# Attention's first steps with loads ordered by need, its last two steps and the FFN weight turning in a new order

## The chip, the cores and the metric

The kernel runs on one core of one Trainium2 chip. The metric is the device time of one execution in microseconds (us). One execution of the kernel before was also recorded by the profiler; every duration below comes from that recording.

## The reference, cut to what matters

Input x is 32 batches of 750 rows of 256 features. Three stages follow each other.

```python
x_out = conv1(x) * sigmoid(adp * conv2(x))                 # stride 2, 12 taps: 375 rows per batch
h = silu(layernorm(x_out) * gamma + beta)                  # tower
q, k, v = l2norm(xn @ Wq + bq), l2norm(xn @ Wk + bk), xn @ Wv + bv     # xn = layernorm(h), 16 heads of 16
out = ((q @ k.T) / n ** sigmoid(m)) @ v                    # per head and batch, no softmax
h = h + out @ Wo + bo                                      # attention
h = h + ffn(layernorm(h))                                  # 256 -> 768 -> 256, 4-bit weights in blocks of 32,
                                                           # activations quantised by the maximum over ALL tokens
```

The attention has no softmax, so the kernel computes q @ (k.T @ v) with the small matrix k.T v first. The quantisation scale of the FFN's input is the maximum over all 32 batches: no FFN product can start before the last batch has gone through attention.

## The kernel before, in words

One program, three blocks: convolution tower, attention, FFN (gate and up products, then down). The engines run their own instruction lists and meet at semaphores; each list is written out by hand. The tower works on batch s and finishes the epilogue of batch s-1 beside it, so at its end the epilogue of batch 31 is left over for attention's lists: `take_last` (L476-483, DVE sums the last two convolution components), `sigmoid_gate` (L372, ACT), `gate_norm` and `scale_rows` (L497-513, DVE), `sigmoid_z` (L376, ACT), `silu_norm` (L515-520, DVE, after which row tile h of batch 31 can be stored), `inv_std` (L416-421, POOL) and `shift` (L495, DVE).

**Loads at the first border.** SP waits until the first convolution half has run for the last batch, then `prep.load` (L128-138) issues nine DMAs: the three QKV weights, m, Wo, three biases for q, k, v and bo, all on one semaphore `consts_in`. Then come the normalised rows' sources h of batches 0 to 2 (L719-721, two DMAs each), the FFN weights for the quantiser (L723) and the store of h of batch 31 (L724). ACT (L141), POOL (L824), DVE (L869) and PE (L962) all wait for the nine. On ACT follow the sigmoid of m (L142), the copy of the QKV weights into their high part (L143), the layernorm of batches 0 and 1 (`normalise`, L765) and `sigmoid_gate`. DVE's list is: low part of the weights (L147, needs L143), then `take_last` of batch 31, then a wait for POOL's head masks (L166 to L172, which start from the sigmoid of m), then attention's steps.

**Attention's steps** (L705, s = 0 to 35). Step s works on up to five batches: turn xn of batch s (PE L968 into bank XNT, ACT L773 and DVE L875 split it into high and low parts xnT), QKV products of batch s-1 (PE L980, 36 matmuls), MWO = masked k.T v times Wo of batch s-3 (PE L1010, ACT L794 copies it to m_wo), turn the normalised h2 of batch s-4 (`xn3`: PE L968, ACT L801, DVE L930 takes its maximum), turn q (PE L968, ACT L811) and form k.T v (PE L1035, DVE L914) of batch s-2, and the query product, att = q times m_wo, of batch s-3 (PE L1047). After it DVE adds the residual and takes the row statistics (L938 to L946), POOL makes scale and shift (L844 to L850), and ACT normalises (L782) for step s+1. DVE also evicts q, k, v of batch s-1 (L891, L894, L907), reduces the squares (L902) and makes inverse norms (L920 to L926); POOL multiplies them in (L838) and adds bo to h (L830).

**The FFN weights.** `WeightQuantiser` runs one stage s at the end of attention's steps 0 to 5 on DVE and POOL: stages 0 to 2 find the block scales on DVE (L209 reduction, L212 tensor_scalar, L214), stages 1 to 3 divide on POOL (L231), stages 2 to 4 round on DVE (L224) and 3 to 5 multiply back on DVE (L218). `ffn_weights` then turns the weights on PE (L1093) in 11 groups over three banks; ACT copies the high part (L1100), DVE the low (L1105). Groups 0 to 5 stand in step 34 ahead of PE's turn of xn3, groups 6 to 10 in step 35.

**The last border.** Steps 33 to 35 have no new batch. In the lists of before, the query product stands last in PE's step, the copy of MWO stands behind `xn3` on ACT, and the residual stands last on DVE. Step 34 on SP also loads the first four tiles of FFN rows (L738). After the last maximum, DVE and POOL reduce it over all lanes (L955, L860) and the FFN block begins (L1440; first product PE L1527).

## Time and profile before

| | us |
|---|---|
| median of 3 runs | 2231.93 (2230.64 to 2235.68) |
| the profiled execution, its own time | 2229.87 |
| its span, first to last instruction | 2228.1 |
| PE busy over the span | 2147.9 (96%) |
| DVE, ACT, POOL busy | 1729.9, 968.5, 844.4 |
| convolution products end, attention's first turn begins | 928.9, 930.7 |
| QKV products of batch 3 begin | 983.0 |
| last full step of attention ends on PE | 1362.8 |
| first FFN product begins | 1405.1 |

The span is what the views divide; 1.77 us of the execution's time lie outside it. PE is the engine whose idle time costs; the busy shares of the others are averages over three stages with different limits. In a row of windows, the last three numbers are the granted clock (1.00 is 2.4 GHz, 0.50 is 1.2 GHz), the share of the DMA engines' time and GB/s. Times are us from the span's start; a timeline row is start, duration, engine, line, operation, output and inputs, count, and in brackets the idle time before and its releaser.

### The profile page before, as it was taken

The page shows a single profiled execution, that of the slowest core. Times are in us where ns is not written, and L with a number is a line of the kernel's source. Part 1 is how long each engine was busy: PE and PEld are TensorE (multiplying, and loading weights), DVE is VectorE, ACT ScalarE, POOL GpSimd, SP SyncE. Part 2 cuts the span into 40 slices and gives each one's busy share as a digit, 9 for nine tenths or more (in the row PEclk, how much of TensorE's full clock was granted, in tenths as well). Part 3 has the DMA queues.
Part 4 walks back from the last instruction along what each step waited for, and adds up shares of the span by engine and source line. Part 5 has one row for each costly group of instructions (what it writes and reads, how often), then busy time and mean ns, then how long its engine had stood idle before and what let it go on. Part 6 is the DMA issues. An engine that isn't in the chain of part 4 may idle for free. (4 is left out here: it accounts for less than half of the span.)

```text
span 2228.1 us, 28903 instructions
## 1 busy us (share of the span) xinstructions
PE 2147.9 (96%) x10868; PEld 1799.9 (81%) x10868; DVE 1729.9 (78%) x2408; ACT 968.5 (43%) x1215; POOL 844.4 (38%) x901
## 2 busy tenths in 40 slices
PE   7999999999999999879999998899999999997999
PEld 4777777777777777668888887688878878877999
DVE  7766666666666666698888886587789999996776
ACT  3211111111111111246655664677579986654554
POOL 2433333333333333355444443222223334223554
PEclk9999999999999999989999999899999999998999
DMA  4111111111111111322223223477557778768983
GB/s 139 54 42 42 42 42 42 42 42 42 42 42 42 42 42 35 106 61 85 84 84 102 87 77 103 167 258 250 236 191 281 277 293 302 283 229 312 306 303 104
DMA packets 88942, 298.35 MB, mean 134 GB/s; under 512 B 10562, under 2 KB 50754, under 8 KB 77282
## 3 DMA queue, kind: packets, MB, share of 16 engines
q1 hardware_dynamic: 88384, 296.22, 38.4%
q8 instruction: 87, 1.43, 0.3%
q10 hardware_dynamic: 418, 0.26, 0.1%
q14 instruction: 53, 0.43, 0.1%
HBM read 159.74 MB, written 136.70 MB: 133 GB/s over the span
## 5 line engine op out<-in xcount | busy, mean ns | idle before, releaser
L586 PE MATMUL bank<-conv_w,s_part 128*125 128x512 f32 x3840 | 896.2, 395 | 4.7 <-DVE s_part L536 4.7
L586 PEld LDWEIGHTS bank<-conv_w,s_part 128*125 128x125 f32 x3840 | 712.9, 186 | 187.3 <-DVE s_part L536 6.0
L1527 PE MATMUL ffn_pair<-x_part,gu_w 128*128 128x500 f32 x2592 | 591.7, 390 | 14.5 <-DVE x_part L1404 8.5
L1527 PEld LDWEIGHTS ffn_pair<-x_part,gu_w 128*128 128x128 f32 x2592 | 486.3, 188 | 119.9 <-DVE x_part L1404 8.9
L439 POOL TENSOR_TENSOR stream<-x_raw 128x252 f32<-128x252 f32 x320 | 220.9, 724 | 388.8 <-DVE s_part L536 352.5
L1376 POOL TENSOR_TENSOR x_part<-x_full,x_part 128x1000 fp32r<-128x1000 f32 x68 | 176.0, 2588 | 382.9 <-ACT x_full L1304 360.4
L390 ACT ACTIVATE s_part<-stream 128x1260 fp32r<-128x1260 f32 x64 | 80.5, 1258 | 419.4 <-PE bank L586 399.6
L536 DVE TENSOR_TENSOR s_part<-stream,s_part 128x1260 fp32r<-128x1260 f32 x64 | 94.1, 1471 | 193.7 <-ACT s_part L390 193.7
L1685 PE MATMUL down_bank<-down_w,o_part 128*125 128x256 f32 x1728 | 206.2, 282 | 14.5 <-DVE o_part L1673 14.5
L1685 PEld LDWEIGHTS down_bank<-down_w,o_part 128*125 128x125 f32 x1728 | 206.0, 188 | 14.9 <-DVE o_part L1673 14.9
L980 PE MATMUL bank<-qkv_w,xnT 128*125 128x256 f32 (+1 forms) x1152 | 213.3, 344 | 0.0
L980 PEld LDWEIGHTS bank<-qkv_w,xnT 128*125 128x125 f32 x1152 | 179.5, 188 | 28.2
L838 POOL TENSOR_TENSOR qk<-qk,inv_norm 125x1536 f32<-125x1536 f32 x32 | 90.2, 2818 | 194.7 <-DVE inv_norm L926 194.7
L1632 POOL TENSOR_TENSOR res<-res,h_rows 125x256 f32<-125x256 f32 x96 | 104.1, 1086 | 109.3 <-ACT res L1657 93.3
L1449 DVE TENSOR_REDUCE g_min<-g 128x1 f32<-128x3000 f32 x24 | 78.7, 3278 | 47.5 <-ACT g L1311 47.5
L376 ACT ACTIVATE y<-y 125x768 f32<-125x768 f32 x32 | 27.1, 847 | 184.8 <-DVE y L512 184.8
L1324 ACT ACTIVATE ui<-ffn_pair,f_u 128x1000 int16<-128x1000 f32 x72 | 77.5, 1091 | 67.8 <-PE ffn_pair L1527 60.2
L1515 DVE TENSOR_TENSOR g<-gs_rows,ui 128x3000 f32<-128x3000 int16 x24 | 104.1, 4337 | 0.8 <-ACT ui L1324 0.8
L1673 DVE TENSOR_TENSOR o_part<-gi,o_part 128x1500 fp32r<-128x1500 int16 x48 | 101.6, 2116 | 1.6
L1311 ACT ACTIVATE g<-ffn_pair 128x1000 f32<-128x1000 f32 x72 | 72.2, 1003 | 60.7 <-PE ffn_pair L1527 60.7
L782 ACT ACTIVATE xn<-h,a_shift,a_rstd 125x256 f32<-125x256 f32 x96 | 50.8, 593 | 109.2 <-POOL a_shift L850 109.2
L1047 PE MATMUL bank<-m_wo,qT 128*125 128x256 f32 x384 | 90.2, 385 | 1.3 <-DVE v L907 1.1
(183 smaller groups left out, 2797.8 us busy)
## 6 DMA issues: line engine op xcount, KB each, us to landing
g_dram<-g SPq DMA_DIRECT2D x24, 1500.0 KB, 5.8
g<-g_dram SPq DMA_DIRECT2D x24, 1500.0 KB, 6.4
o_dram<-g SPq DMA_DIRECT2D x21, 1500.0 KB, 5.9
x_raw<-in_xT SPq DMA_DIRECT2D x128, 187.5 KB, 2.5
h_dram<-h SPq DMA_DIRECT2D x64, 336.0 KB
h_rows<-h_dram SPq DMA_DIRECT2D x64, 336.0 KB
gs_dram<-gs SPq DMA_DIRECT2D x24, 750.0 KB, 4.0
gs_rows<-gs_dram SPq DMA_DIRECT2D x24, 750.0 KB, 7.3
```

What stands on the lines that cost most here:

```text
L439: ins = pool.tensor_tensor(stream[:, :, f], x_raw[:, k % 2, :, p:p + 3 * SL - 2:3], x_raw[:, k % 2, :, q:q + 3 * SL - 2:3], op)
L536: dve.tensor_tensor(s_part[1][:, k % 2], stream[:], s_part[0][:, k % 2].bitcast(F32), ALU.subtract).then_inc(s_lo, 1)
L586: mm = pe.matmul(conv_bank(s, i)[0:TOK], s_part[a_][:, c, ph, POS[i], grp:grp + TOK], conv_w[b_][:, w, POS[i]], start=(first and j == 0), ...
L838: pool.tensor_tensor(rows, rows, inv_norm[:, np_, :, None].broadcast_to([TOK, NH3, HD]), ALU.mult).then_inc(qkn_ready, 1)
L980: mm = pe.matmul(dst, xnT[a_][par][:, c, t * TOK:(t + 1) * TOK], qkv_w[b_][:, c, lo:hi], start=(c == 0 and i == 0), stop=(c == CH - 1 and ...
L1047: mm = pe.matmul(dst, qT[:, mp, c, t * TOK:(t + 1) * TOK], m_wo[:, c], start=(c == 0), stop=(c == CH - 1))
L1376: pool.tensor_tensor(x_part[1][:, m % SLOTS], x_full, x_part[0][:, m % SLOTS].bitcast(F32), ALU.subtract).then_inc(part_ready, 1)
L1515: dve.tensor_tensor(o[:, n % G_RING], gs_rows[:, n % G_RING], ui[:, n % 2], ALU.mult).then_inc(o_ready, 1)
L1527: mm = pe.matmul(dst, gu_w[a_][:, c, w0:w0 + 128], parts[b_][:, c], start=(c == 0 and i == 0), stop=(c == CH - 1 and i == 2))
L1632: pool.tensor_tensor(res[:, i % RES_RING, t], res[:, i % RES_RING, t], h2[:, i % H2_RING, t], ALU.add).then_inc(res_ready, 1)
L1673: dve.tensor_tensor(o_part[1][:, j % 2], oi[:, j % OI_RING], o_part[0][:, j % 2].bitcast(F32), ALU.subtract).then_inc(lo_ready, 1)
L1685: mm = pe.matmul(bank[k % NB][0:TOK, 0:D], o_part[a_][:, j % 2, c, e * TOK:(e + 1) * TOK], down_w[b_][:, c], start=(c == 0 and i == 0), st ...
```

## The change

The QKV weights get a semaphore of their own and are loaded first, then h of batches 0 to 2, then the six other constants. ACT copies the QKV weights as soon as they are there and takes the sigmoid of m (`exponents`) behind the layernorm of batches 0 and 1; ACT normalises batches 2 and 3 early in steps 1 and 2. DVE's `silu_norm` of batch 31 moves from the front of step 1 behind its inverse norms; POOL's `inv_std` for it moves behind its own multiplication. The quantiser's six stages move from steps 0 to 5 to steps 4 to 9. In steps 33 and 34 the query product and the residual move to the front (in step 34 behind the first four groups of the weight turning, with seven groups behind them), and in step 33 PE turns `xn3` last. On ACT the copy of MWO comes first in steps 33 and 34. The residual gains a wait for the shift of the batch before. The amount of arithmetic and of data moved is the same. Bodies that only move are cut here.

```diff
@@ -123,12 +123,15 @@
...
+        self.qkv_in = sem("qkv_in")
...
-    def load(self, sp):
+    def load_weights(self, sp):
         sp.sem_inc(self.arena_free, 1)
         for i, name in enumerate(("WqT", "WkT", "WvT")):
-            sp.dma_start(self.qkv_w_raw[:, :, i * D:(i + 1) * D], self.a[name]).then_inc(self.consts_in, 16)
+            sp.dma_start(self.qkv_w_raw[:, :, i * D:(i + 1) * D], self.a[name]).then_inc(self.qkv_in, 16)
+
+    def load(self, sp):
@@ -138,9 +141,12 @@
...
     def scalar(self, act):
-        act.wait_ge(self.consts_in, 16 * 9)
+        act.wait_ge(self.qkv_in, 16 * 3)
+        act.activation(self.qkv_w[0], self.qkv_w_raw, ACT.Copy).then_inc(self.qkv_w_hi, 1)
+
+    def exponents(self, act):
+        act.wait_ge(self.consts_in, 16 * 6)
         act.activation(self.m_exp, self.m_rep, ACT.Sigmoid).then_inc(self.m_steps, 1)
-        act.activation(self.qkv_w[0], self.qkv_w_raw, ACT.Copy).then_inc(self.qkv_w_hi, 1)
@@ -713,10 +719,11 @@
...
-        prep.load(sp)
+        prep.load_weights(sp)
         for n in range(3):
             conv.stored(sp, n)
             token_rows(sp, h[:, n], dram["h"][n], h_in[n])
+        prep.load(sp)
@@ -773,7 +791,12 @@
...
-            weights.scalar(act, s - B - 2)
+            if 0 < s < 3:
+                normalise(s + 1)
+            if s > B and has(3):
+                combined(s - 3)
+            if s == B + 2:
+                weights.scalar(act, 0)
@@ -787,11 +810,12 @@
...
-            if has(3):
-                m = s - 3
-                act.wait_ge(mwo_done, m + 1)
-                wait(act, att_done, 2 * m)
-                act.activation(m_wo[:].rearrange("p c d -> p (c d)"), MWO[:], ACT.Copy).then_inc(mwo_ready, 1)
+            if s == B + 2:
+                weights.scalar(act, 1)
+            if s <= B and has(3):
+                combined(s - 3)
+            if s > B and has(2):
+                queries(s - 2, par)
@@ -803,17 +827,14 @@
...
-            if has(2):
-                n = s - 2
-                wait(act, att_done, 2 * (n - 1))
...
-            if 0 < s and s + 1 < B:
+            if s <= B and has(2):
+                queries(s - 2, par)
+            if 3 <= s and s + 1 < B:
                 normalise(s + 1)
 
         for n in range(2):
             normalise(n)
+        prep.exponents(act)
         conv.sigmoid_gate(act, B - 1)
         steps(run)
@@ -829,14 +850,16 @@
...
-            if s < 2:
-                conv.inv_std(pool, s, B - 1)
+            if s == 0:
+                conv.inv_std(pool, 0, B - 1)
             if has(1):
...
+            if s == 1:
+                conv.inv_std(pool, 1, B - 1)
@@ -851,8 +874,8 @@
...
-            if s < 6:
-                quant.gpsimd(pool, s)
+            if 4 <= s < 10:
+                quant.gpsimd(pool, s - 4)
@@ -865,8 +888,24 @@
...
+        def residual(m, mp):
+            wait(dve, h2_stored[mp], moved(mp, m))
+            wait(dve, xn3_ready, 3 * (m - 1))
+            dve.wait_ge(h_bo_ready, m + 1)
+            dve.wait_ge(att_done, 2 * m + 2)
+            dve.tensor_tensor(h2[:, mp, 0:2], ATT[0][0:TOK].rearrange("p (t d) -> p t d", t=2),
+                              h[:, m % H_RING, 0:2], ALU.add).then_inc(h2_ready, 1)
+            dve.tensor_tensor(h2[:, mp, 2], ATT[1][0:TOK, 0:D], h[:, m % H_RING, 2], ALU.add).then_inc(h2_ready, 1)
+            dve.wait_ge(h2_ready, 2 * m + 2)
+            for t in range(T):
+                dve.bn_stats(stats[:, t], h2[:, mp, t]).then_inc(stats_ready, 1)
+            dve.wait_ge(stats_ready, 3 * m + 3)
+            wait(dve, shift_ready, m)
+            for t in range(T):
+                dve.bn_aggr(mv[:, t], stats[:, t]).then_inc(mv_ready, 1)
@@ -874,13 +913,16 @@
...
-            weights.vector(dve, s - B - 2)
+            if s == B + 2:
+                weights.vector(dve, 0)
+            if s > B and has(3):
+                residual(s - 3, 1 - par)
+            if s == B + 2:
+                weights.vector(dve, 1)
             if s == 0:
                 conv.shift(dve, B - 2)
                 conv.gate_norm(dve, B - 1)
                 conv.scale_rows(dve, B - 1)
-            if s == 1:
-                conv.silu_norm(dve, B - 1)
@@ -924,31 +966,20 @@
...
+            if s == 1:
+                conv.silu_norm(dve, B - 1)
             if has(4):
                 m = s - 4
...
-            if has(3):
-                m, mp = s - 3, 1 - par
...
+            if s <= B and has(3):
+                residual(s - 3, 1 - par)
...
-            if s < 6:
-                quant.vector(dve, s)
+            if 4 <= s < 10:
+                quant.vector(dve, s - 4)
@@ -986,6 +1017,27 @@
...
+        def product(s, m, mp):
+            pe.wait_ge(mwo_ready, m + 1)
+            pe.wait_ge(qT_ready, 2 * m + 2)
+            if s <= B:
+                pe.wait_ge(v_ready, 2 * (s - 1) + 2)
+            else:
+                pe.wait_ge(h2_ready, 2 * m)
...
+        def turn_rows(s, m, par):
+            pe.wait_ge(xn3_ready, 3 * m + 3)
+            if s <= B:
+                pe.wait_ge(qk_ready, 3 * (s - 1) + 2)
+            transposes(XN3T, xn3[:, par], xn3T_done)
@@ -1009,19 +1061,22 @@
...
+            if s == B + 1:
+                product(s, s - 3, 1 - par)
             if s == B + 2:
                 pe.wait_ge(qT_ready, 2 * B)
                 pe.wait_ge(headm_ready, B)
-            weights.tensor(pe, s - B - 2)
-            if has(4):
-                m = s - 4
-                pe.wait_ge(xn3_ready, 3 * m + 3)
-                if has(1):
-                    pe.wait_ge(qk_ready, 3 * (s - 1) + 2)
-                transposes(XN3T, xn3[:, par], xn3T_done)
+                weights.tensor(pe, 0)
+                product(s, s - 3, 1 - par)
+                weights.tensor(pe, 1)
+            if s != B + 1 and has(4):
+                turn_rows(s, s - 4, par)
             if has(2):
                 n = s - 2
                 pe.wait_ge(qkn_ready, n + 1)
+                if s > B:
+                    pe.wait_ge(qT_ready, 2 * n)
+                    pe.wait_ge(headm_ready, n)
                 if has(0):
@@ -1035,19 +1090,10 @@
...
-            if has(3):
-                m, mp = s - 3, 1 - par
-                pe.wait_ge(mwo_ready, m + 1)
...
+            if s <= B and has(3):
+                product(s, s - 3, 1 - par)
+            if s == B + 1:
+                turn_rows(s, s - 4, par)
@@ -1079,8 +1125,7 @@
...
-    quarter = len(groups) // 2 + 1
-    span = range(quarter), range(quarter, len(groups))
+    span = range(4), range(4, len(groups))
```

## Rows read from the trace of the kernel before

**Rows 1.** Windows: 24 steady steps, last border. After the width: PE, PEld, DVE, ACT, POOL.
```profile
1038.00:1350.00 312.00, 312.00 (x1963) 278.65 (x1962) 258.82 (x600) 184.24 (x405) 145.88 (x145) 1.00 0.27 87
1363.00:1405.00 42.00, 20.82 (x104) 17.30 (x102) 17.79 (x44) 17.66 (x34) 7.00 (x14) 0.76 0.36 117
```

**Rows 2.** Timeline of all engines at the first border, steps 0 to 2.
```profile
927.51 0.20 ACT L142 ACTIVATE m_exp<-m_rep 128x2 f32<-128x2 f32 x1 [13.70 <-DMA bias_o<-in_bo]
...
928.98 2.44 POOL L172 TENSOR_SCALAR head_mask<-block_ones,inv_scaling 128x128 f32<-128x128 f32 x2
...
929.13 1.82 DVE L147 TENSOR_TENSOR qkv_w<-qkv_w_raw,qkv_w 128x1536 fp32r<-128x1536 f32 x1 [5.08 <-ACT qkv_w L143]
...
930.88 0.68 DVE L478 SCALAR_TENSOR_TENSOR y<-bank,y 125x512 f32<-125x512 f32 x1
...
935.02 1.00 DVE L875 TENSOR_TENSOR xnT<-bank,xnT 128x375 fp32r<-128x375 f32 x2 [1.47 <-ACT xnT L773]
...
940.12 2.85 DVE L512 SCALAR_TENSOR_TENSOR y<-y,small,gamma_beta 125x256 f32<-125x256 f32 x3 [0.39 <-POOL small L421]
942.89 1.74 DVE L209 TENSOR_REDUCE w_gate_scale<-w_gate_raw 128x48 f32<-128x1536 f32 x1
...
948.44 1.85 DVE L891 TENSOR_TENSOR qk<-bank,bias_qkv 125x512 f32<-125x512 f32 x3
...
952.83 0.42 DVE L907 TENSOR_TENSOR v<-bank,bias_qkv 125x256 f32<-125x256 f32 x1
...
955.92 7.40 PE L980 MATMUL bank<-qkv_w,xnT 128*125 128x512 f32 x36
```

**Rows 3.** Timeline of PE: the QKV products of batches 3, 4 and 6.
```profile
983.04 6.56 PE L980 MATMUL bank<-qkv_w,xnT 128*125 128x512 f32 x36
...
997.38 6.55 PE L980 MATMUL bank<-qkv_w,xnT 128*125 128x512 f32 x36
...
1024.91 6.55 PE L980 MATMUL bank<-qkv_w,xnT 128*125 128x512 f32 x36
```

**Rows 4.** Timelines of POOL and DVE: quantiser work, and one steady step's end of statistics.
```profile
970.41 2.78 POOL L231 TENSOR_TENSOR w_up_raw<-w_up_raw,w_up_inv 128x1536 f32<-128x1536 f32 x1
...
985.15 1.73 DVE L218 TENSOR_TENSOR w_gate_raw<-w_gate_q,w_gate_scale 128x1536 f32<-128x1536 int16 x1
...
1326.76 0.31 DVE L946 BATCH_NORM_AGGREGATE a_mv<-a_stats 125x2 f32<-125x6 f32 x3
...
1328.75 1.86 POOL L830 TENSOR_TENSOR h_rows<-h_rows,bias_o 125x768 f32<-125x768 f32 x1
```

**Rows 5.** The quantiser's lines L212 and L224 on DVE: duration ns min/median/max, start.
```profile
L212 DVE TENSOR_SCALAR w_gate_scale<-w_gate_scale x1: 188/188/188, 944.7 to 944.7; 128x48 f32<-128x48 f32 x1
L212 DVE TENSOR_SCALAR w_up_scale<-w_up_scale x1: 1237/1237/1237, 956.6 to 956.6; 128x48 f32<-128x48 f32 x1
L224 DVE TENSOR_SCALAR w_gate_q<-w_gate_raw x1: 3110/3110/3110, 970.9 to 970.9; 128x1536 int16<-128x1536 f32 x1
L224 DVE TENSOR_SCALAR w_up_q<-w_up_raw x1: 954/954/954, 986.8 to 986.8; 128x1536 int16<-128x1536 f32 x1
```

**Rows 6.** Timeline of PE at the last border, steps 33 to 35, first FFN products.
```profile
1368.93 1.51 PE L968 MATMUL bank<-ident,xn 125*128 125x125 f32 x6 [5.24 <-ACT xn L782]
...
1374.05 2.82 PE L1047 MATMUL bank<-m_wo,qT 128*125 128x256 f32 x12
...
1384.21 4.44 PE L1047 MATMUL bank<-m_wo,qT 128*125 128x256 f32 x12
...
1395.06 1.51 PE L968 MATMUL bank<-ident,xn 125*128 125x125 f32 x6 [2.17 <-ACT xn L782]
1405.06 1.20 PE L1527 MATMUL ffn_pair<-x_part,gu_w 128*128 128x500 f32 x2 [8.48 <-DVE x_part L1404]
```

**Rows 7.** Timeline of ACT at the last border.
```profile
1367.29 1.58 ACT L782 ACTIVATE xn<-h,a_shift,a_rstd 125x256 f32<-125x256 f32 x3 [7.01 <-POOL a_shift L850]
...
1378.10 1.25 ACT L1100 ACTIVATE gu_w<-bank 128x384 fp32r<-128x384 f32 x3 [5.89 <-PE bank L1093]
```

More of the change, by code:

```diff
@@ L766, in normalise, with combined, queries @@
                                bias=shift_all[:, n, t:t + 1]).then_inc(xn_ready, 1)
+        def combined(m):
+            act.wait_ge(mwo_done, m + 1)
+            wait(act, att_done, 2 * m)
+            act.activation(m_wo[:].rearrange("p c d -> p (c d)"), MWO[:], ACT.Copy).then_inc(mwo_ready, 1)
+        def queries(n, par):
+            wait(act, att_done, 2 * (n - 1))
+            for c in range(CH):
+                act.wait_ge(qT_done, 2 * n + c + 1)
+                act.activation(qT[:, par, c], QT[c][:, 0:N], ACT.Copy).then_inc(qT_ready, 1)
         def run(s, par, has):
@@ L805, in run @@
                 act.activation(nr[:], norm2[:], ACT.Sqrt).then_inc(root_ready, 1)
-            if has(2):
-                n = s - 2
-                wait(act, att_done, 2 * (n - 1))
-                for c in range(CH):
-                    act.wait_ge(qT_done, 2 * n + c + 1)
-                    act.activation(qT[:, par, c], QT[c][:, 0:N], ACT.Copy).then_inc(qT_ready, 1)
-            if 0 < s and s + 1 < B:
+            if s <= B and has(2):
+                queries(s - 2, par)
+            if 3 <= s and s + 1 < B:
                 normalise(s + 1)
@@ L823, in _ @@
         prep.gpsimd(pool)
-        pool.wait_ge(prep.consts_in, 16 * 9)
+        pool.wait_ge(prep.consts_in, 16 * 6)
         def run(s, par, has):
@@ L961, in _ @@
         pe.wait_ge(prep.built, 3)
-        pe.wait_ge(prep.consts_in, 16 * 9)
+        pe.wait_ge(prep.consts_in, 16 * 6)
         def transposes(dst, src, done):
@@ L988, in qkv @@
                 product(V2[0:TOK, 0:D] if t == 2 else V01[0:TOK, t * D:(t + 1) * D], t, 2 * D, 3 * D, v_done)
+        def product(s, m, mp):
[5 more added lines that the diff above has]
+                pe.wait_ge(h2_ready, 2 * m)
+            for t in range(T):
+                dst = ATT[1][0:TOK, 0:D] if t == 2 else ATT[0][0:TOK, t * D:(t + 1) * D]
+                for c in range(CH):
+                    mm = pe.matmul(dst, qT[:, mp, c, t * TOK:(t + 1) * TOK], m_wo[:, c],
+                                   start=(c == 0), stop=(c == CH - 1))
+                if t:
+                    mm.then_inc(att_done, 1)
+        def turn_rows(s, m, par):
[3 more added lines that the diff above has]
+            transposes(XN3T, xn3[:, par], xn3T_done)
         def run(s, par, has):
@@ L1037, in run @@
                 mm.then_inc(headm_done, 1)
-            if has(3):
-                m, mp = s - 3, 1 - par
-                pe.wait_ge(mwo_ready, m + 1)
-                pe.wait_ge(qT_ready, 2 * m + 2)
-                if has(1):
-                    pe.wait_ge(v_ready, 2 * (s - 1) + 2)
-                for t in range(T):
-                    dst = ATT[1][0:TOK, 0:D] if t == 2 else ATT[0][0:TOK, t * D:(t + 1) * D]
-                    for c in range(CH):
-                        mm = pe.matmul(dst, qT[:, mp, c, t * TOK:(t + 1) * TOK], m_wo[:, c],
-                                       start=(c == 0), stop=(c == CH - 1))
-                    if t:
-                        mm.then_inc(att_done, 1)
+            if s <= B and has(3):
+                product(s, s - 3, 1 - par)
+            if s == B + 1:
+                turn_rows(s, s - 4, par)
         steps(run)
```

15 lines of the change are left out of this document (1 added, 14 removed).

## The prediction

> **What bounds the kernel now.** I read the page first: PE is busy for 96% of the span, so the question is where the other 4% lie and whether the change touches them. The windows by stage answer it. Over 24 steady steps of attention PE is busy for all 312 us, so a full step costs 13.0 us and nothing can be won there [rows 1]. In the 42 us between the last full step and the first FFN product PE is busy for 20.8 us, at a mean clock of 0.76 [rows 1]. The timeline shows the like at the first border: the convolution ends at 928.9, and the second QKV products, 7.4 us of PE's work, start only at 955.92 [rows 2]. So both borders are chains of short operations on DVE, ACT and POOL, with PE waiting. In between, DVE has 258.8 of 312 us [rows 1], about 10.8 us of each 13.0: it has room for roughly 2 us a step, and the quantiser is to move into these steps.
>
> **First border, the loads.** Now ACT idles 13.70 us until bo, last of nine constants, has landed at 927.5, and only then copies the QKV weights; DVE's low part (L147) follows at 929.13, and `take_last` behind it starts at 930.88, though its inputs were there from 926 to 929 [rows 2]. Changed, the three weights are first in the queue, as now, but nobody waits for the rest: DVE does L147's 1.82 us while PE still convolves, and `take_last` ends some 0.7 us after the last convolution product, at 929.6. The six constants now stand behind 1.15 MB of h. The sum of bytes is unchanged and now all have landed by 929, so I put the constants at 929.2; PE, ACT, POOL and DVE wait there. The masks are next: from the sigmoid's start at 927.51 to 931.42 is 3.9 us, of which L172 is 2.44, beside L147 [rows 2]. Without L147 beside it I take 2.6, between nothing saved and L172 at half: masks at 931.9. DVE's xnT of batch 0 then ends at 932.9 instead of 936.02 [rows 2]: 3.1 won.
>
> **First border, the order on DVE.** From there to the end of L512 DVE has the tower's epilogue, 936.02 to 942.97, 6.95 us [rows 2]; it stays, and ends at 939.9. Then stands the quantiser's stage 0 (L209, 1.74 and its followers), xnT of batch 1 and `silu_norm`, until the evictions begin at 948.44, 5.5 us later [rows 2]. Changed, only ACT's two steps and xnT are there, some 2.2 us: evictions at 942.1. To the end of L907 it is 4.81 us [rows 2], so 946.9. PE waited 2.7 us longer for ACT's xn of batch 2, which now is made first. QKV of batch 1 starts at about 947.1 instead of 955.92: 8.8 won. `silu_norm` and POOL's `inv_std` come later; behind them are SP's store of h of batch 31 and the load of h of batch 3, issued about 950 instead of 947.9, for which ACT's early `normalise(3)` now holds up the squares. I let the next two steps take 27.4 us, against 27.12 from 955.92 to 983.04 [rows 2, 3]: QKV of batch 3 starts 8.5 us earlier. The cover of this is 954, h's landing; each us later costs one.
>
> **The quantiser in full steps.** Its stages 3 to 5 already run in full steps and stretch three of them: 983.04 to 1024.91 is 41.87 us for three, 2.8 over 39.1 [rows 3]. That is paid before and after. New are stages 0 to 2 in steps 4 to 6. The first of the three periods shows the rule: 14.34 us with L218 (1.73) and L224 (0.95) between the residual and the next evictions, so a period is about 11.5 plus the stage's time once this passes 13.0 [rows 3, 4]. Stage 0 is L209 1.74, L212 0.19, L214 about 0.45: 2.4, if nothing blocks it. L212 took 0.19 once and 1.24 twice, ending just when a POOL operation ended, and L224 took 3.11 with POOL's L231 and L830 beside it; alone it takes 0.95 [rows 5]. In a full step POOL starts its next long operation (L830 1.86, or L231 2.78 in steps 5 and 6) 1.68 us after the last statistic [rows 4]; L209 ends 1.66 us after it, so L212 and POOL meet within 0.03 us. If DVE is first, the stages cost 2.4, 2.4 and 5.6 and stretch their steps by 0.8, 0.8 and 4.0, 5.6 in all; if POOL is first, 4.1, 5.0 and 7.3, 11.6 in all. I take the middle, 8.6, since the two are level. Net of the first border: 8.5 minus 8.6, **-0.1 us** (-3 to +3).
>
> This collision has a rule. The Trainium skill ("SBUF — State Buffer", Who interferes with whom) says that a tensor_scalar in a 2-port mode and a POOL operation exclude each other for a whole instruction, first come first served, and that a tensor_reduce never contends. By that rule the trace agrees for L212 (1.24 against 0.19), and the sum would lie at one of the two ends, not between them.
>
> **The rest of a step.** The residual's added wait for the shift of the batch before is met a step earlier, and costs nothing. The early copies of MWO and q and the moved `inv_std` are the same instructions on ACT and POOL, which idle for nearly half of each step [rows 1].
>
> **Last border.** Now PE idles 5.24 us to 1368.93 for xn3, then turns and forms k.T v at half clock, and the query product of batch 30 comes at 1374.05, that of batch 31 at 1384.21, ending at 1388.65 [rows 6]. Changed: MWO ends at 1363.7; ACT, idle then [rows 7], copies it in 0.6; the query product runs 1364.4 to 1367.2, hiding most of the wait for xn3 (ready at 1368.87 [rows 7]); turn of q and k.T v end at 1369.3, the turn of xn3 at 1370.0. DVE's residual of batch 30 (2.5) and the masked k.T v end at 1370.2; MWO of 31 to 1371.3; four weight groups to 1373.4, the fourth held by a bank; the last query product 1373.4 to 1376.2, 12.4 earlier. Behind it now stand DVE's residual (2.5), seven groups instead of five, and on ACT their copies ahead of xn3 of batch 31. At ACT's 0.42 a group [rows 7] and some 0.5 to 0.65 for DVE's part, DVE starts at 1378.7 and the banks let ACT finish at about 1382.2; xn3T of 30 and xn3 of 31 follow to 1384.7. The last turn starts there instead of 1395.06 [rows 6]: **10.4 us** won. SP's four row loads and the stores of h2 and xn3T move forward with it; the 2 MB of loads end by 1380, before anything waits. From the last turn to the FFN's first product it stays 10.0 us [rows 6]. What is late next is ACT: the group copies, then xn3.
>
> **The sum.** 10.4 - 0.1 = 10.3 us. Against the profiled execution's own 2229.87 this gives 2219.6; the profiled one is 2.1 under the median of the runs, 2231.93, so on that scale it is 2221.6. I give 2220.5, between. A measurement of this kernel can tell about 0.2%, 4.5 us, from no change.
>
> **The rivals.**
> *POOL wins each meeting.* The lock of the page is this rival's mechanism: L212 and L224 wait for L830 and L231 in all three steps, as L224 did once [rows 5]. The stretch is 11.6, not 8.6, and the time 2223.5. For it: POOL's start is 0.02 us ahead of L212's. Against: these steps drift. Chance 0.15.
> *The loads give nothing.* The six constants wait behind h and land 3 us later than I say, so the masks set xnT's start where it is now. For it: bo took 7.3 us to land even now. Against: nothing is queued behind it any more. The 3.1 are lost: 2223.6. Chance 0.14.
> *The seven groups eat the last border.* If each goes PE, ACT, DVE, PE in turn without overlap, some 1.5 us each, 10.5 us lie between the residual and xn3 where I count 6: 2225. For it: three banks only, and DVE is held by the residual. Chance 0.11.
> *Slower: steps 4 to 6 cost more than both borders give.* If POOL's divisions (2.78 each, three of them) also hold back scale, shift and the multiplication that PE's turn of q waits for, nothing is hidden: 16.4 of DVE and 8.3 of POOL stretch by 24.7 where 18.9 are won. 2231.9 + 5.8 is 2237.7, some 2237 on my scale. It decides from 23.4 us of stretch, 7.8 a step. Against: in the three steps of [rows 3] two such divisions ran and cost 2.8 in all. Chance 0.03.
> *The change doesn't do it.* The query product waits anyway, for m_wo or q; then only the start moves and the time is 2231. Chance 0.03.
>
> **How the numbers follow.** My forecast, 2217 to 2224, has 0.54. The three milder rivals reach 2225, the ends of the unknowns together (-3 at the first border, 6 instead of 10.4 at the last) 2228, and DVE winning each meeting with a last border of 12 about 2214: the range is 2214 to 2227.5. Faster by over 0.2%, below 2227.5: 0.9; within: 0.06; slower: 0.04.
>
> **What would show it.** `take_last` ends near 929.7 and xnT of batch 0 near 933; QKV of batch 1 starts near 947 and of batch 3 near 974.5; the three periods that follow the fourth batch's QKV sum to some 48 us; L212 in steps 4 to 6 lasts either 0.2 or about 2; PE's idle after 1363 is under 1 us per wait until the last groups; the last turn to the first product is 10.0. I am wrong if the six constants land after 932, if the quantised steps take 16 us each or more, or if PE still idles some 5 us before the last two query products.

## The result, and the profile after

The changed kernel takes **2219.16 us** (median of 4 runs, 2216.87 to 2220.98); the kernel before, run on the same chip, 2231.3 (2230.64 to 2235.68). The ratio is 0.9945, with a 95% interval of 0.9933 to 0.9957: about 12 us faster. The forecast was 2220.5, in a range of 2214.0 to 2227.5. The total is right, in part by luck: several of its terms are not, with errors of both signs. The profiled execution of the changed kernel took 2220.98 (span 2219.2), 1.8 above the median, where that of before was below its own; so the pair of profiles differs by only 8.9 us.

| start or end, us | before | forecast | after |
|---|---|---|---|
| constants landed, sigmoid of m starts | 927.51 | 929.2 | 927.96 |
| xnT of batch 0 ends | 936.02 | 932.9 | 931.96 |
| QKV products of batch 1 | 955.92 | 947.1 | 946.44 |
| QKV products of batch 3 | 983.04 | 974.5 | 973.05 |
| QKV products of batch 10 (quantiser done) | 1077.06 | 1077.2 | 1072.53 |
| last query product | 1384.21 | 1373.4 | 1368.86 |
| first FFN product | 1405.06 | 1394.8 | 1390.97 |
| down products | 2017.32 | 2007.0 | 2009.21 |

(The forecasts of batch 10, of the first FFN product and of the down products are the start before with the terms of the sum taken off: 0.1 later, then 10.3 earlier.) At the first FFN product 14.1 us are won, at the down products 8.1.

**First border.** Timeline of all engines, kernel after, to be read against [rows 2]; the lines moved (L143 is now L145, L147 L153, L172 L178, L478 L484, L875 L914, L891 L933, L907 L949, L980 L1011):

```profile
921.68 1.49 ACT L145 ACTIVATE qkv_w<-qkv_w_raw 128x1536 fp32r<-128x1536 f32 x1 [8.03 <-DMA qkv_w_raw<-in_WvT]
...
923.81 1.75 DVE L153 TENSOR_TENSOR qkv_w<-qkv_w_raw,qkv_w 128x1536 fp32r<-128x1536 f32 x1
925.98 0.69 DVE L484 SCALAR_TENSOR_TENSOR y<-bank,y 125x512 f32<-125x512 f32 x1 [0.41 <-PE bank L592]
...
927.96 0.20 ACT L149 ACTIVATE m_exp<-m_rep 128x2 f32<-128x2 f32 x1 [1.62 <-DMA bias_o<-in_bo]
...
929.43 1.20 POOL L178 TENSOR_SCALAR head_mask<-block_ones,inv_scaling 128x128 f32<-128x128 f32 x2
...
930.95 1.01 DVE L914 TENSOR_TENSOR xnT<-bank,xnT 128x375 fp32r<-128x375 f32 x2 [1.47 <-ACT xnT L791]
...
941.51 1.88 DVE L933 TENSOR_TENSOR qk<-bank,bias_qkv 125x512 f32<-125x512 f32 x3
...
945.92 0.42 DVE L949 TENSOR_TENSOR v<-bank,bias_qkv 125x256 f32<-125x256 f32 x1
...
946.44 8.87 PE L1011 MATMUL bank<-qkv_w,xnT 128*125 128x512 f32 x36 [2.48 <-issue]
...
949.72 0.53 SPq L77 DMA_DIRECT2D h_rows<-h_dram  x1
...
952.66 1.80 DVE L501 SCALAR_TENSOR_TENSOR shift_all<-small,rstd_all 125x3 f32<-125x3 f32 x1 [1.45 <-POOL rstd_all L427]
...
954.03 1.59 ACT L772 ACTIVATE xn<-h_rows,shift_all,rstd_all 125x256 f32<-125x256 f32 x3 [6.96 <-DMA h_rows<-h_dram]
```

DVE's low part of the weights now lies beside the convolution. ACT still waits for bo, last in the queue, but for 1.62 us at its end and not 13.70. The two masks take 1.20 us where they took 2.44 beside DVE's L147. `normalise(3)` waits 6.96 us for h of batch 3, which lands at 954.03, as the forecast had it (954). But DVE is not free earlier: its L501 (`shift`) waits 1.45 us for POOL's `inv_std`, moved behind POOL's own multiplication, and its next evictions start only at 954.38.

**The full steps.** PE's QKV products of batches 4 to 7, kernel after, against [rows 3]; those of batch 3 start at 973.05:

```profile
986.09 6.55 PE L1011 MATMUL bank<-qkv_w,xnT 128*125 128x512 f32 x36
...
999.72 6.56 PE L1011 MATMUL bank<-qkv_w,xnT 128*125 128x512 f32 x36
...
1013.26 6.55 PE L1011 MATMUL bank<-qkv_w,xnT 128*125 128x512 f32 x36
...
1030.52 6.56 PE L1011 MATMUL bank<-qkv_w,xnT 128*125 128x512 f32 x36
```

The step without the quantiser takes 13.04 us (973.05 to 986.09); its stages 0 to 2 stretch the next three to 13.63, 13.54 and 17.26. To batch 10 (1072.53) come three steps longer by 2.9 together (2.8 before).

**Last border.** PE, kernel after, against [rows 6] (L1047 is now L1031, L1093 L1138, L968 L999, L1527 L1572):

```profile
1359.85 2.85 PE L1031 MATMUL bank<-m_wo,qT 128*125 128x256 f32 x12 [0.69 <-ACT m_wo L778]
...
1368.86 2.75 PE L1031 MATMUL bank<-m_wo,qT 128*125 128x256 f32 x12
...
1374.73 0.89 PE L1138 MATMUL bank<-ident,w_up_raw 128*128 128x128 f32 x3 [2.14 <-DVE gu_w L1150]
...
1381.08 1.05 PE L999 MATMUL bank<-ident,xn 125*128 125x125 f32 x6 [2.19 <-ACT xn L805]
1390.97 1.62 PE L1572 MATMUL ffn_pair<-x_part,gu_w 128*128 128x500 f32 x3 [8.84 <-DVE x_part L1449]
```

The wait of 5.24 us in [rows 6] is gone; 0.69 stands before the product of batch 30. Windows of after (PE, PEld, DVE, ACT, POOL, then granted clock, DMA share, GB/s): the 42 us ahead of the first FFN product, against [rows 1]:

```profile
1349.00:1391.00 42.00, 27.12 (x168) 23.73 (x166) 25.31 (x58) 22.91 (x46) 8.79 (x17) 0.85 0.38 129
```

PE is busy for 27.1 us of them instead of 20.8, at a mean granted clock of 0.85 instead of 0.76.

**Where it is given back.** The FFN block was not changed, yet it takes 618.24 us from its first product to the down products, 612.26 before. The third unit after the maximum of the up products waits for POOL. POOL and PE there, before:

```profile
1809.83 0.38 POOL L1391 PARTITION_ALL_REDUCE u_top<-u_row  x1 [7.50 <-PE ffn_pair L1527]
...
1819.56 2.29 POOL L1376 TENSOR_TENSOR x_part<-x_full,x_part 128x1000 fp32r<-128x1000 f32 x1 [9.34 <-issue]
...
1821.90 1.62 PE L1527 MATMUL ffn_pair<-x_part,gu_w 128*128 128x500 f32 x3 [3.87 <-POOL x_part L1376]
```

and after:

```profile
1795.92 0.38 POOL L1436 PARTITION_ALL_REDUCE u_top<-u_row  x1 [7.50 <-PE ffn_pair L1572]
...
1809.55 3.06 POOL L1421 TENSOR_TENSOR x_part<-x_full,x_part 128x1000 fp32r<-128x1000 f32 x1 [13.24 <-issue]
...
1812.66 1.62 PE L1572 MATMUL ffn_pair<-x_part,gu_w 128*128 128x500 f32 x3 [8.54 <-POOL x_part L1421]
```

POOL stands for 9.34 or 13.24 us between the reduction over the lanes and its next subtraction, waiting for nothing that the profile shows ("issue"; in the changed kernel ACT had made its input by 1793.80); PE waits 3.87 or 8.54 for what POOL then makes. This was in no step of the forecast.

### The profile page after: what moved, and what is told of

Same layout as the page of the kernel before. It is cut to its first block and busy times, and to the rows that moved or that the text cites. A ratio compares the mean times of both kernels' runs of the same rounds, so it can differ in the third digit from the quotient of the medians.

```text
span 2219.2 us, 28935 instructions
## 1 busy us (share of the span) xinstructions
PE 2145.4 (97%) x10868; PEld 1797.3 (81%) x10868; DVE 1734.5 (78%) x2408; ACT 968.5 (44%) x1215; POOL 843.9 (38%) x901
## 5 line engine op out<-in xcount | busy, mean ns | idle before, releaser
L1572 PE MATMUL ffn_pair<-x_part,gu_w 128*128 128x500 f32 x2592 | 593.3, 391 | 19.3 <-DVE x_part L1449 8.8
L1572 PEld LDWEIGHTS ffn_pair<-x_part,gu_w 128*128 128x128 f32 x2592 | 487.8, 189 | 124.8 <-DVE x_part L1449 9.2
L1011 PE MATMUL bank<-qkv_w,xnT 128*125 128x256 f32 (+1 forms) x1152 | 212.2, 342 | 2.5 <-issue 2.5
L1011 PEld LDWEIGHTS bank<-qkv_w,xnT 128*125 128x125 f32 x1152 | 178.5, 187 | 30.8 <-issue 2.8
L382 ACT ACTIVATE y<-y 125x768 f32<-125x768 f32 x32 | 27.1, 848 | 185.2 <-DVE y L518 185.2
L1031 PE MATMUL bank<-m_wo,qT 128*125 128x256 f32 x384 | 88.6, 380 | 2.4 <-DVE v L949 1.7
```

What stands on the lines that cost most here:

```text
L1011: mm = pe.matmul(dst, xnT[a_][par][:, c, t * TOK:(t + 1) * TOK], qkv_w[b_][:, c, lo:hi], start=(c == 0 and i == 0), stop=(c == CH - 1 and ...
L1031: mm = pe.matmul(dst, qT[:, mp, c, t * TOK:(t + 1) * TOK], m_wo[:, c], start=(c == 0), stop=(c == CH - 1))
L1572: mm = pe.matmul(dst, gu_w[a_][:, c, w0:w0 + 128], parts[b_][:, c], start=(c == 0 and i == 0), stop=(c == CH - 1 and i == 2))
```

## The experiments

The first eight, and the twelfth, are single executions with a profile; the kernel before took 2228.16, 2229.16 and 2231.88 beside them. The whole times carry the FFN wait just shown, so they are read by landmarks ahead of it: QKV of batch 1, 3 and 10, and the first FFN product.

These landmarks move by themselves too. Six profiles have the same code up to the products of batch 3: those of the changed kernel (973.05 and, in experiment 11, 972.83) and of experiments 4, 7, 8 and 9 (974.39 to 975.05). The 1.3 to 2.2 us between the two groups go with PE's granted clock in the step before, 1.00 in the first group and 0.83 in the second. The changed kernel and experiment 9:

```profile
960.00:970.00 10.00, 9.92 (x65) 8.96 (x66) 7.07 (x15) 4.07 (x9) 4.63 (x2) 1.00 0.01 2
...
960.00:970.00 10.00, 9.48 (x47) 8.10 (x48) 5.95 (x12) 3.14 (x7) 4.61 (x2) 0.83 0.01 2
```

So a difference under some 2 us at batch 3 or later, between single profiles, shows nothing by itself.

**1. The loads alone, on the kernel before.**

```diff
-        prep.load(sp)
+        prep.load_weights(sp)
...
+        prep.load(sp)
...
-        act.wait_ge(self.consts_in, 16 * 9)
+        act.wait_ge(self.qkv_in, 16 * 3)
```

> The kernel before with the order of loads alone: QKV weights on their own semaphore, then h of batches 0 to 2, then the six constants; the sigmoid of m behind the layernorm of batches 0 and 1. Theory (each part of the first border pays by itself): xnT of batch 0 ends near 932 instead of 936.0, and the 4 us stay: QKV of batch 1 near 952, of batch 10 near 1073 (1077.06 before), first FFN product near 1401 (1405.06 before). Rival (the loads only pay together with the order on DVE): the 4 us are taken back within two steps by the quantiser or by h of batch 3, and QKV of batch 10 starts at 1076 or later.

2224.49 us. xnT of batch 0 ends at 932.09, 3.9 us earlier; the products of batch 1 start at 952.63 (3.3 earlier), of batch 10 at 1074.08, and the first FFN product comes at 1402.28 (2.8 earlier). So the load order by itself keeps about 3 us.

**2. The quantiser back in steps 0 to 5, the rest as changed.**

```diff
-            if 4 <= s < 10:
-                quant.vector(dve, s - 4)
+            if s < 6:
+                quant.vector(dve, s)
```

(and the same on POOL)

> The changed kernel with the quantiser's six stages back in steps 0 to 5. Theory (the move is about even: it frees the first steps and stretches full ones): QKV of batch 3 starts some 7 us later than in the changed kernel (980 against 973.05), the stretch of 5.3 us for stages 0 to 2 is gone, and QKV of batch 10 starts near 1074 (1072.53 changed). Rival (the first steps have room for stages 0 to 2 beside the wait for h of batch 3): QKV of batch 3 is at most 3 us later and batch 10 starts near 1070, so that the move cost 2 to 3 us.

2221.98 us. The products of batch 3 start at 979.24, 6.2 later than in the changed kernel, those of batch 10 at 1073.24, 0.7 later; the first FFN product 0.7 later. From batch 3 to batch 10 it is 94.00 us instead of 99.48. The move of the quantiser wins 4.2 to 6.4 us at the border (against the 972.83 to 975.05 above) and pays 5.5 in the full steps. At batch 10 it lies among the profiles of the changed order: 1072.31 to 1074.48 in the changed kernel, its repeat and experiments 4, 8 and 9. The move is an exchange, as the forecast had it, and whether it wins or loses anything can't be told.

**3. The last border alone, on the kernel before** (the diff of steps 33 and 34, nothing else).

> The kernel before with the order of the last border alone (steps 33 to 35 and the split of the weight groups 4 and 7). Theory (the two borders are independent): QKV of batch 10 as before, 1077.1, and the first FFN product 9.5 us earlier than before, near 1395.5. Rival (part of the 14.1 us at the first FFN product comes from both together): the gain at the last border alone is under 8 or over 11 us. For the pause of PE in the FFN ahead of the fourth up unit (3.87 us before, 8.54 changed): if the change lengthens it, it is over 7 here too or under 5 in e1; if it varies by itself, it differs among these runs without order.

2221.77 us. From the products of batch 10 (1077.53) to the first FFN product (1394.83) it is 317.30 us, against 328.00 before and 318.44 after. The kernel before once more (experiment 12) has 327.03 there, so the last border gives 8.6 to 10.7 us with or without the rest: the two borders don't depend on each other.

**4. Six groups and five instead of four and seven.**

```diff
-    span = range(4), range(4, len(groups))
+    span = range(6), range(6, len(groups))
```

> The changed kernel with six weight groups ahead of the last query product and five behind it, as before the change. Theory (the last query product starts the chain that ends the border, so every group ahead of it costs): the last query product starts about 1.5 us later than 1368.86, and the first FFN product 0.5 to 1.5 us later than 1390.97, since the tail has two groups less. Rival (the tail of groups on ACT ahead of the last xn3 sets the end): the first FFN product starts earlier, near 1390.

2216.60 us. The last query product starts 0.9 us later counted from batch 10, but the first FFN product 0.4 us earlier (318.07 from batch 10). The eight other profiles with seven groups behind the product and the quantiser done by batch 10 lie between 317.30 and 318.49, so these 0.4 us are within their spread. What an early product wins, the longer row of groups behind it takes back.

**5. `silu_norm` and `inv_std` of batch 31 at their old places.**

```diff
+            if s == 1:
+                conv.silu_norm(dve, B - 1)
             if s == 2:
                 conv.shift(dve, B - 1)
```

> The changed kernel with silu_norm of batch 31 back at the front of step 1 on DVE and inv_std ahead of POOL's multiplication. Theory (the evictions of batch 0 then wait 2.4 us, and the store of h of batch 31 and the load of h of batch 3 come earlier): QKV of batch 1 starts 2.4 us later than 946.44, near 948.8, but the wait of ACT for h of batch 3 (6.96 us to 954.03) shrinks, so that QKV of batch 3 is 0.5 to 1.5 us later than 973.05. Rival (h of batch 3 is what sets step 2): QKV of batch 3 is not later at all, or earlier.

2212.70 us. The products of batch 1 start 1.7 us later (948.18), those of batch 3 at 973.15 against 973.05. Making room ahead of batch 1 brings nothing. That h of batch 3 sets the next step, the reason expected, is not what the trace shows: here its load is issued 7 us earlier (942.75 instead of 949.72), ACT doesn't wait for it, and batch 3 still comes at the same time. DVE starts its evictions 1.8 us earlier and then waits for PE, whose granted clock is 0.73 from 948.2 to 957.0:

```profile
952.56 0.68 DVE L933 TENSOR_TENSOR qk<-bank,bias_qkv 125x512 f32<-125x512 f32 x1
953.44 0.69 DVE L933 TENSOR_TENSOR qk<-bank,bias_qkv 125x512 f32<-125x512 f32 x1 [0.20 <-PE bank L1009]
...
956.26 0.69 DVE L936 TENSOR_TENSOR v<-bank,bias_qkv 125x512 f32<-125x512 f32 x1 [0.73 <-PE bank L1009]
```

In the changed kernel POOL's late `inv_std` holds DVE up by about as much, and the eviction of v starts at 956.18. (The whole time is 8.3 us below the changed kernel's profiled execution; 4.3 of them are the FFN wait, 4.22 instead of 8.54.)

**6. The old load order, the rest as changed.**

```diff
-        act.wait_ge(self.qkv_in, 16 * 3)
+        act.wait_ge(self.consts_in, 16 * 9)
```

> The changed kernel with the nine constants on one semaphore ahead of h again. Theory (the load order is worth 3 us on its own, as e1 showed, and the same here): xnT of batch 0 starts near 935 instead of 930.95, QKV of batch 1 near 950.5, and QKV of batch 10 near 1075.5 against 1072.53. Rival (here h of batch 3 comes later by the same amount or covers it): QKV of batch 3 within 1 us of 973.05.

2224.39 us. The products of batch 1 start at 949.40 (3.0 later), of batch 3 at 977.41 (4.4 later), and of batch 10 at 1080.26, 7.7 later. Part of the 4.4 is the clock, 0.83 here too ahead of batch 3: against the profiles above that have the same 0.83 the products of batch 3 are 2.4 to 3.0 later, so the load order is again worth about 3. The last 3.3 us come from elsewhere, and the timeline of this kernel shows from where (L218 is the tensor_scalar that was L212, L237 POOL's division that was L231):

```profile
1004.07 6.56 PE L1011 MATMUL bank<-qkv_w,xnT 128*125 128x512 f32 x36
...
1007.96 2.83 DVE L218 TENSOR_SCALAR w_up_scale<-w_up_scale 128x48 f32<-128x48 f32 x1
1007.97 2.78 POOL L237 TENSOR_TENSOR w_gate_raw<-w_gate_raw,w_gate_inv 128x1536 f32<-128x1536 f32 x1
...
1020.93 1.41 PE L1011 MATMUL bank<-qkv_w,xnT 128*125 128x512 f32 x5
```

The changed kernel, all three stages:

```profile
990.07 0.19 DVE L218 TENSOR_SCALAR w_gate_scale<-w_gate_scale 128x48 f32<-128x48 f32 x1
990.10 1.88 POOL L851 TENSOR_TENSOR h_rows<-h_rows,bias_o 125x768 f32<-125x768 f32 x1
...
1003.62 0.19 DVE L218 TENSOR_SCALAR w_up_scale<-w_up_scale 128x48 f32<-128x48 f32 x1
1003.62 2.83 POOL L237 TENSOR_TENSOR w_gate_raw<-w_gate_raw,w_gate_inv 128x1536 f32<-128x1536 f32 x1
...
1017.16 0.19 DVE L218 TENSOR_SCALAR w_down_scale<-w_down_scale 128x48 f32<-128x48 f32 x1
1017.17 2.82 POOL L237 TENSOR_TENSOR w_up_raw<-w_up_raw,w_up_inv 128x1536 f32<-128x1536 f32 x1
1017.75 3.06 DVE L230 TENSOR_SCALAR w_gate_q<-w_gate_raw 128x1536 int16<-128x1536 f32 x1
```

DVE's small operation and POOL's long one start within 0.03 us of each other in every pair. Three times DVE was first (0.19 us); in experiment 6, once, it lasted as long as POOL's (2.83), and the step took 16.86 us instead of 13.54. L230, started behind POOL, took 3.06 where it takes 0.95 alone. A start up to 0.03 us apart, then, is worth 3.3 us. In the seven profiles with the quantiser in steps 4 to 9 there are 21 such meetings, and DVE was first in 20.

**7. The quantiser spread over steps 4 to 15, one operation a step.**

```diff
-            if 4 <= s < 10:
+            if 4 <= s < 16:
                 quant.vector(dve, s - 4)
```

(`WeightQuantiser.vector` does, by `i, part = divmod(s, 4)`, the reduction, the scale and its reciprocal, the rounding, or the multiplication of weight i; POOL divides in part 1.)

> The changed kernel with the quantiser in twelve steps, 4 to 15, one operation each: reduction; scale and reciprocal, with POOL's division; rounding; multiplying back. Theory (a full step has about 1.8 us of room on DVE, and stretches only by what passes it): the steps with 1.7, 0.6 and 0.95 us cost nothing and the three with the two-input multiplication 0.4 each: the excess of 8.06 us (5.31 for stages 0 to 2, 2.75 for 3 to 5) falls to 1 to 2, and QKV of batch 16 starts 6 to 7 us earlier than 1150.75. Rival (each operation costs a stretch by holding POOL or ACT, however small): the excess stays over 5 us.

2211.34 us. From batch 3 to batch 16 it is 170.89 us, against 177.70 after: 13 periods of 13.04 are 169.5, so the stretch falls from 8.2 to 1.4. It came in three steps of 13.5; L222 (the tensor_scalar) took 0.16 and L227 (the rounding) 0.93. Here are the two operations for the first weight:

```profile
1003.15 0.16 DVE L222 TENSOR_SCALAR w_gate_scale<-w_gate_scale 128x48 f32<-128x48 f32 x1
...
1016.19 0.93 DVE L227 TENSOR_SCALAR w_gate_q<-w_gate_raw 128x1536 int16<-128x1536 f32 x1
```

The three longer steps are those of the multiplication: a full step hides the reduction (1.72 us) whole, and 1.25 of the 1.72 us of the multiplication, somewhat less than the 2 us that [rows 1] promised. Most of the 8 us paid for the quantiser was its bunching, with the wait of L230 behind POOL (2.1 us) in it, and not its amount.

**8. POOL's subtraction for the unit ahead of the reduction.**

```diff
-            for m in range(NFT + 5, 2 * NFT + 2):
+            for m in range(NFT + 5, 2 * NFT + 3):
                 split(m)
             pool.wait_ge(u_row_ready, 1)
             pool.partition_all_reduce(u_top[:], u_row[:], 128, RMAX).then_inc(u_all_ready, 1)
```

> The changed kernel with POOL's low part of the third unit after the up maximum put ahead of the all-reduce of that maximum instead of behind it. PE waited for it 3.6 to 8.6 us in six profiles. Theory (POOL issues nothing for 9 to 13 us after a partition_all_reduce, whatever waits): that wait of PE goes, the all-reduce is about 1 us later, and the down products start 3 to 7 us earlier counted from the first FFN product (618.2 us changed, 612.3 before). Rival (POOL is held by the DVE operations that run then, L1461, L1466 and L1560): the operation is late in either place, or the next one waits as long, and under 1 us is won.

2226.05 us, slower. Its timeline:

```profile
1794.30 2.76 POOL L1421 TENSOR_TENSOR x_part<-x_full,x_part 128x1000 fp32r<-128x1000 f32 x1 [5.45 <-ACT x_full L1349]
...
1806.26 0.38 POOL L1436 PARTITION_ALL_REDUCE u_top<-u_row  x1 [9.20 <-issue]
...
1808.75 13.61 PE L1572 MATMUL ffn_pair<-x_part,gu_w 128*128 128x500 f32 x49 [9.71 <-ACT ui L1369]
```

The subtraction is done at 1797.06, and the reduction, whose input DVE had made by 1796.21, starts 9.20 us later. POOL thus stands still at the change from one kind of operation to the other, in both directions. In the changed kernel the way in is hidden in the 7.50 us that POOL waits for PE anyway, and the way back costs; here the way in costs, and PE waits 9.71.

**9. DVE makes the low half of that unit.**

```diff
-LOW_BY_VECTOR = 0, 1, NFT + 3, NFT + 5
+LOW_BY_VECTOR = 0, 1, NFT + 3, NFT + 5, 2 * NFT + 2
...
+            split_low(LOW_BY_VECTOR[4])
```

> The changed kernel, with the low half of the third unit after the up maximum split by the vector engine instead of by POOL. Theory (POOL takes 9 to 13 us to come back from the partition maximum to ordinary work, and that unit is the first that needs it): TensorE's wait for that unit, 8.54 us in the changed kernel's profile and 3.62 to 8.55 in the other runs, falls under 2 us, the vector engine works some 1.2 us more there, and the median comes out at 2212 to 2215 us with less spread. Rival: the next unit that POOL splits finds it still away and waits as long; then under 1 us is won, the sum of the waits of these units stays 4 to 8 us, and the time is 2217 to 2221.

2216.27 us (4 runs, 2213.98 to 2216.71), ratio to the kernel before 0.9929 (0.9914 to 0.9945); the changed kernel beside it, 2218.73. Its timeline:

```profile
1798.31 0.38 POOL L1436 PARTITION_ALL_REDUCE u_top<-u_row  x1 [7.50 <-PE ffn_pair L1573]
...
1810.20 2.32 POOL L1421 TENSOR_TENSOR x_part<-x_full,x_part 128x1000 fp32r<-128x1000 f32 x1 [11.51 <-ACT x_full L1349]
1811.14 9.96 PE L1573 MATMUL ffn_pair<-x_part,gu_w 128*128 128x500 f32 x36 [1.93 <-ACT ui L1369]
```

The wait of 8.54 is gone and waits of 1.93 and 0.37 stand in its place: the theory held on the mechanism. All four times lie below the five of the changed kernel beside it (2217.01 to 2221.08). From the first FFN product to the down products it takes 611.91 us; the unchanged stage took 611.78 to 618.64 behind the new last border, so this one profile does not measure the gain. The median came out 1.3 us above the range expected. About 1.6 us of that profile lie ahead of the FFN, whose first product starts at 1392.59: the products of batch 3 came at 975.05 in this run, with the clock at 0.83.

**10. All of it: 7 and 9, with 4 and 5.**

> The changed kernel with the quantiser spread over steps 4 to 15, the vector engine's split of the unit after the up maximum, the groups of the last turns six and five, and the silu and inverse deviation of the second step at their old places. Theory: 6.8 us less from the spread quantiser, 4 to 5 less from the split, 0.4 less from the groups, within 1 of nothing from the silu, so 2205 to 2209 us. Rival (the split brings nothing, as in the rival of the run of it alone): 2210 to 2213. Slower than the changed kernel only if POOL, now dividing until step 15, holds up the transposes' operands.

2207.51 us (4 runs, 2206.17 to 2209.2), ratio 0.9893 (0.9877 to 0.9908): 23 us faster than before, 11 faster than the changed kernel. First FFN product at 1384.38, down products at 1996.58. It is the fastest version of this study.

**11 and 12. The changed kernel and the kernel before once more, nothing edited.**

> The changed kernel once more, nothing edited, for the spread of its own time. Theory (POOL's return from the partition maximum comes out differently from run to run): median 2218 to 2221 us, single times 3 to 5 us apart, and in this profile a wait of TensorE for the third unit after the up maximum that is anywhere between 3.5 and 9 us, with the first FFN product within 1.5 us of 1390.97. Rival (the wait of 8.54 us belongs to this order of the work): it is within 0.5 us of 8.54 again and the times lie within 2 us.

> The kernel before once more, nothing edited, to see whether the wait behind the up maximum is its own property. Theory (POOL's return from the partition maximum takes a time that differs from run to run in every version): the wait for the third unit after the up maximum is again anywhere between 3.6 and 8.6 us, in its first profile 3.87, and differs from that by over 0.5; the QKV products of batch 1, 3 and 10 start within 1 us of 955.92, 983.04 and 1077.06 and the first FFN product within 1.5 us of 1405.06, since nothing of POOL's return stands ahead of them. Rival (the short wait belongs to the order of the kernel before, the long one to the changed kernel's): 3.87 again within 0.5 us.

The changed kernel: 2218.73 us (5 runs, 2217.01 to 2221.08), ratio 0.9945 (0.9932 to 0.9959). First FFN product at 1390.76, 0.2 from the first profile; wait for POOL 6.07 instead of 8.54. The kernel before: 2233.15 us, first FFN product at 1404.93. POOL and PE in it:

```profile
1810.73 0.38 POOL L1391 PARTITION_ALL_REDUCE u_top<-u_row  x1 [7.50 <-PE ffn_pair L1527]
...
1822.74 2.28 POOL L1376 TENSOR_TENSOR x_part<-x_full,x_part 128x1000 fp32r<-128x1000 f32 x1 [11.62 <-issue]
...
1825.08 15.18 PE L1527 MATMUL ffn_pair<-x_part,gu_w 128*128 128x500 f32 x55 [6.14 <-POOL x_part L1376]
```

Unedited, the kernel before waits 3.87 in one run and 6.14 in another, the changed one 8.54 and 6.07. A wait that belongs to one order of the work, the rival in both, is refuted. In the runs 1 to 7 it was 3.62, 8.55, 6.34, 4.16, 4.22, 5.89 and 5.46. With two profiles each, the FFN stage takes 614.4 us before (612.26 and 616.51) and 616.6 after (618.24 and 614.95). Over all eleven profiles with this FFN code it takes 610.34 to 618.64; without the wait it still takes 606.7 to 610.4, so POOL's pause is most of the spread and not all.

## Why the prediction was right, and where it was not

The total came out 1.3 us from the forecast, on a sum of errors of both signs.

**First border, the loads: right, 3.1 forecast, 4.1 measured.** The constants landed at 927.96, not 929.2. From there to the end of the masks it took 2.67 us (927.96 to 930.63), forecast 2.6, with L178 at half of its old duration, which was the lower bound. The rival that the loads give nothing fell: they landed 0.45 us later than before, and only the sigmoid, with the masks behind it, waited for them. Alone (experiments 1 and 6) they carry about 3 us.

**First border, the order on DVE: right.** Batch 1 at 946.44 (forecast 947.1), batch 3 at 973.05 (974.5). Experiment 2 shows that the quantiser's place makes 4.2 to 6.4 us of it. Experiment 5 shows that the move of `silu_norm` makes none. The forecast let the next two steps take 27.4 us; they took 26.6. It named the landing of h of batch 3 (954) as the cover. The landing was as forecast, but it is not shown to limit anything: with h loaded 7 us earlier the products of batch 3 started at the same time, and what DVE waited for was POOL's `inv_std` in the one kernel and PE's products at the lower clock in the other.

**The quantiser in full steps: mis-sized, 8.6 forecast, 5.3 measured.** This is the step "I take the middle, 8.6, since the two are level". DVE was first in all three meetings (0.19, 0.19, 0.19), L230 waited for POOL (3.06): the stretches were 0.59, 0.50 and 4.22 us against 0.8, 0.8 and 4.0 forecast for that case. So the end of the range was priced to 0.3 us. The middle is not a mean that a run tends to, but one lost meeting of three: experiment 6 has it, with 8.7 us for these stages. The Trainium skill ("SBUF — State Buffer", Who interferes with whom) has the exclusion for a whole instruction; the trace agrees: 0.19 when DVE is first, 2.83 when POOL starts with it and wins, and 1.24 in [rows 5] when POOL's operation is already under way and DVE waits for what is left. POOL first in all three was given 0.15 as a rival; it was first once in 21. Net, the first border gave 4.5 us, not -0.1 (2.6 to 5.6 over all profiles with this code), of which the loads are about 3.

**Last border: right, 10.4 forecast, 9.6 measured** from batch 10 to the first FFN product (8.6 against the second profile of the kernel before). The last query product came 10.8 us earlier counted from batch 10 (1384.21 less 1368.86 less 4.53) where 10.8 stood in the landmarks of the forecast (1384.21 to 1373.4), and the last turn 9.45 where 10.4 were expected. So what was mis-sized is the row of groups behind the last product: from its start to the last turn it is 12.2 us, where 11.3 were forecast (10.9 before, with five groups). The waits in it, 2.14 us for DVE's low part and 2.19 for xn3, are not new: 2.03 and 2.17 stood there before. Last turn to first product took 9.9, forecast 10.0. The rival that seven groups eat the border fell (against five they cost 0.4 us at most, experiment 4).

**What no step had: the FFN.** The forecast carried the 10.3 us unchanged through 830 us of work behind the border. At its first product 14.0 to 14.3 us were won in every pair of profiles of the unedited kernels (12.1 to 12.5 with the lower clock at the first border, experiments 8 and 9); the unedited kernels differ by 2.2 us in the FFN stage on the mean of two profiles, and 14.1 less these 2.2 is the 12 us between the medians. The FFN wait is a property of both kernels and varies from run to run; whether its mean differs between them can't be told from two profiles each, and stays open. The first border was forecast 4.6 us too small, the last 0.8 too large, and the FFN gave back about 2 that no term had: that the total came within 1.3 us is luck of signs. The first border's 4.5 us even lie outside the -3 to +3 that were stated for it.

## What to carry to other kernels

When an estimate rests on which of two engines is first, and the profile shows them within a few hundredths of a microsecond, forecast each meeting's two outcomes, not their mean; and then take the pair apart, as experiment 7 does. Extra work in "full" steps is hidden up to the slack of the fullest engine in each step: 12 short pieces cost 1.4 us where the bunched six stages cost 8.2. Before reading 1 or 2 us out of a landmark, look at where the same landmark stands in other profiles of the same code, and at the granted clock ahead of it. And look for "issue" waits of some ten microseconds anywhere in the program, even in a stage the change doesn't touch, before summing a change of the same size against one profiled execution.

## What the runs showed of the hardware that was not expected

POOL stands still when it goes from tensor operations to the reduction over lanes or back: 9.20 us into it in experiment 8, 8.97 (experiment 1) to 13.24 out of it in the kernels whose wait is named above as "issue". Windows of the changed kernel over the 6 us ahead of the reduction of the products' maximum (POOL waits 5.94 there, "issue") and over its pause after the up maximum:

```profile
1616.00:1622.00 6.00, 6.00 (x28) 4.95 (x28) 1.21 (x2) 6.00 (x3) 0.38 (x1) 1.00 0.00 0
...
1796.00:1810.00 14.00, 8.12 (x36) 6.28 (x34) 13.45 (x9) 9.47 (x6) 0.76 (x2) 0.94 0.99 363
```

The short pause lies where the DMA engines are idle (share 0.00), the long one where they are full (0.99, 363 GB/s); in the unedited repeat it was 6.07 and 11.55, in the kernel before 6.01 and 9.34. The same goes for one kind of change alone, the way into a reduction: in all fourteen profiles POOL idles 5.73 to 6.07 us ahead of the maximum of the products, at a DMA share of 0.01, and 9.39 to 11.31 us ahead of the gate's maximum (L1428 in the changed kernel), at 0.98 to 1.00. (In the changed kernel 8.3 of its 10.75 us come after DVE had made the input.) The Trainium skill ("GPSIMD Engine Reference", 2.1 Instruction dispatch) says that the first call to a freshly loaded POOL kernel pays some 6 us of loading code, with no instruction for it in the profile. The three short pauses agree with that figure; the long ones would be the same load queued behind data, which fits the windows but was not tried by a run of its own: no run holds the DMA engines idle at one of the long pauses.
